# Splitting the joined stage's loop over pairs in two, at a border found on the chip, without loop hints

## The chip, the core and the metric

The kernel runs on one core of a Trainium2 chip. The metric is the device time of one execution in microseconds (us). Engines that matter: TensorE (PE, with its weight loads PEld), VectorE (DVE), ScalarE (ACT), GpSimd (POOL), SyncE (SP, which issues plain DMAs), and the 16 DMA engines. Each engine has a sequencer that takes its instructions in order; waits, register operations, branches and register loads are the sequencer's own and are not counted as busy time of the engine.

## What is computed

A graph block on 12500 nodes with 64 features and 200000 edges (`src`, `dst`, sorted by `dst`; destinations crowd at low numbers, as the square of a uniform draw):

```python
h = relu(layernorm(x))                      # first network: three graph convolutions
src1, dst1 = edges + self loops
norm = dinv[src1] * dinv[dst1]              # dinv = 1/sqrt(in-degree with the loop)
for W, b in three layers:
    h = segment_sum((h @ W)[src1] * norm, dst1) + b      # relu after the first two
x = x + h
h = relu(layernorm(x))                      # second network: one message layer
msg = (h @ W_pre.T + b_pre)[src] * (edge_attr @ W_rad.T + b_rad)
x = x + silu(segment_sum(msg, dst) @ W_post.T + b_post)
```

## The kernel before

Nodes are cut into 98 windows of 128. The first 48 windows (the head: 6144 nodes, into which most edges go) are treated as a dense matrix of edge counts, from source to destination; the tail's edges are gathered row by row and summed by one-hot products.

**Preparation.** DVE finds from `dst`, for each sub of 8 destination nodes, in which tile of 128 edges its edges begin and how many tiles they touch beyond the first two (its *extras*). Both numbers go to `sub_table` (line 993 writes the last of them and sets `sub_ready`). It also finds, with the block numbers `block_no` and `block_min` in a corner of `sumT`, the first edge block that belongs to the tail, and writes `mode` (lines 939 to 955). Layer norm and the first projection follow on DVE, ACT and PE.

**The joined stage** (`build_and_first_layer`) builds the counts and at once runs the first layer. It is one loop over 24 pairs of head windows on each engine, `long_loop(eng, 0, PAIRS)`, a `Fori` with `hint_back_edge=True`, which emits a prefetch hint at the loop's top. A pair has two windows (h = 0, 1) of 16 subs: 32 subs in 4 slots (j) of 8.

- DVE, `subs` (lines 1081 to 1100): per sub one tile of source hots (`tile_hots`, line 721) and two joint hots (`joint_hot`, line 1012), into one of 4 buffer sets; it waits for the set with `main_used`. Before every fourth sub it loads 8 registers for the next four subs (line 1087): four first tiles, four counts of extras. Then, under `dve.If(n > 0)` (line 1094), one source hot and one joint hot for each extra tile, in a loop over two and an odd one. After each 8 subs: the dense result of the pair before (`take_dense`, lines 779 to 784), a sum of found edges, and, `If(i < at.rounds)` (line 1127), an edge block: 8 hots (line 715), the sum of the block before (line 753), and a look whether the block is wide (line 757).
- PE, `sub_product` (lines 1459 to 1481): per sub 2 x 2 products for the counts (line 1432), under `pe.If(n > 0)` the extras'; then a step of 7 dense products of the window before (line 1439), in 14 of 16 subs; in the other two a small mark (line 1448). After 8 subs the edge block's 8 products (line 1311), if due.
- ACT evicts each sub's counts as 8-bit numbers (line 608); SP writes a finished window's counts (1568 KB) to DRAM (line 439), for the second and third layer; POOL gathers rows for the edge blocks (line 526).

The edge blocks last for `at.rounds` pairs: 15 of the 24 with these inputs. The order on each engine is the program's; semaphores tie them together.

**After it:** two passes with dense windows (lines 1331 and 1311), the last pass over all 49 rounds of edge blocks (gathers on POOL), and the closing. Their loops on DVE and PE (lines 819 and 1368) are `long_loop`s too. A pass REDO (skipped here by a branch at line 813) stands ready for edges that the counts could not hold.

Of the kernel before, what the change touches and what calls it, by code (L numbers as in the profile page):

```python
# [26 lines left out]
I32 = mybir.dt.int32  # L27
ALU = mybir.AluOpType
# [42 lines left out]
assert BLOCKS % SLOTS == 0 and SUB * WINDOWS <= STRIDE and (P // SUB) % SETS == 0 and WINDOWS % GROUP == 0 and GROUPS % 2 == 0 and HEAD % 2 == 0 and P // SUB // SETS == 4  # L71
assert DENSE_STEP * (TURNS - QUIET_TURNS) == WINDOWS
# [12 lines left out]
def gnn_program(nc, x, src, dst, radial, W1, b1, W2, b2, W3, b3, W_pre, b_pre, W_rad, b_rad, W_post, b_post, out):  # L85
    ctx = ExitStack()
    with ctx:
# [102 lines left out]
        block_no = sumT[0:1, 4 * SUBS:4 * SUBS + BLOCKS]  # L190
        block_min = sumT[0:1, 4 * SUBS + BLOCKS:4 * SUBS + 2 * BLOCKS]
# [10 lines left out]
        mode_f = sbuf("mode_f", [1, 8])  # L202
        mode = sbuf("mode", [1, 8], I32)
# [185 lines left out]

        def long_loop(eng, first, end):  # L390
            return nc.Fori(first, end, engines=[eng.engine], hint_back_edge=True)
# [169 lines left out]
        def _(act):  # L561
# [55 lines left out]
            with long_loop(act, 0, PAIRS) as i:  # L617
                for h in range(2):
                    act.wait_ge(counts_written[h], i * 16 + 16)
                    act.wait_ge(found_kept, i * 2 + (h + 1))  # L620
                    act.wait_ge(dense_ready, i * 2 + (h + 1))
                    for t in range(TURNS):
                        evict(i, h, t)
                        if t % (TURNS // 2) == TURNS // 2 - 1:
                            j = 2 * h + t // (TURNS // 2)
                            with act.If(i < at.rounds - 1):
                                act.wait_ge(gathered[j], at.gathers(i))
                                stage_rows(at, i + 1, j)
# [46 lines left out]
        def _(dve):  # L675
# [126 lines left out]
            def edge_pass(p):  # L802
# [10 lines left out]
                with dve.If(at.rounds > 0) if p == REDO else nullcontext():  # L813
# [5 lines left out]
                    with long_loop(dve, 0, at.rounds) as i:  # L819
# [122 lines left out]
            then(nc.vector.tensor_tensor(block_min, block_min, block_no, ALU.add))  # L942
            settle()
# [47 lines left out]
            then(nc.vector.tensor_copy(sub_i, sub_tmp))  # L991
            settle()
# [87 lines left out]
            def subs(s4):  # L1080
                for a in range(SETS):
                    sub = s4 * SETS + a
                    t0 = counted(tile_regs[a], EDGES // P)
                    n = counted(more_regs[a], TILES // EXTRA)
                    if a == SETS - 1:

                        dve.load(tile_regs + more_regs, sub_table[0:1, bass.ds((s4 + 1) * (2 * SETS), 2 * SETS)])  # L1087

                    dve.wait_ge(main_used, s4 * SETS + (a + 1))
                    tile_hots(src_main[a], iota_main, src_rem[:, bass.ds(t0, MAIN)])  # L1090
                    for k in range(MAIN):
                        made = joint_hot(joint_main[a][k], sub, t0 + k)
                    made.then_inc(main_ready, 1)
                    with dve.If(n > 0):  # L1094
                        with dve.If(n > 1):
                            with dve.Fori(0, n >> 1) as m2:
                                for b in range(2):
                                    extra_hots(b, sub, extra_tile(t0, m2 * 2 + b))
                        with dve.If((n & 1) > 0):
                            extra_hots(0, sub, extra_tile(t0, n - 1))  # L1100
# [7 lines left out]
            def build_and_first_layer():  # L1108
                dve.wait_ge(table_written, 16 * GROUPS)
                at = Pass(dve, FUSED)  # L1110
                with long_loop(dve, 0, PAIRS) as i:
                    for j in range(SLOTS):
                        h = j // 2
                        for q in range(2):
                            subs(i * (2 * P // SUB // SETS) + (j * 2 + q))
# [11 lines left out]
                        with dve.If(i < at.rounds):  # L1127
                            whole_block(at, i, j)
                            if j:
                                add_sum(at, i, j - 1, D)  # L1130
                            add_more(at, i, j, ps_more_fused[j % 2])
                keep_found(PAIRS - 1, 1)
# [135 lines left out]
        def _(pe):  # L1268
# [88 lines left out]
            def edge_pass(p):  # L1357
# [9 lines left out]
                with pe.If(at.rounds > 0) if p == REDO else nullcontext():  # L1367
                    with long_loop(pe, 0, at.rounds) as i:
# [90 lines left out]
            def sub_product(i, h, turn):  # L1459
                a = turn % SETS  # L1460
                n = nc.s_assert_within(pe.snap(more_regs[a]), 0, TILES // EXTRA,
                                       skip_runtime_bounds_check_because="it was made from a count of edges")
                if a == SETS - 1:

                    pe.load(more_regs, sub_table[0:1, bass.ds(i * (4 * TURNS) + ((h * TURNS + turn + 1) * 2 + SETS), SETS)])
# [8 lines left out]
                with pe.If(n > 0):  # L1474
                    with pe.If(n > 1):
                        with pe.Fori(0, n >> 1):
                            for b in range(2):
                                extra_tiles(to, b)
                    with pe.If((n & 1) > 0):
                        extra_tiles(to, 0)  # L1480

            def build_and_first_layer():
                at = Pass(pe, FUSED)
                with long_loop(pe, 0, PAIRS) as i:
                    for j in range(SLOTS):
                        h = j // 2
                        for u in range(TURNS // 2):
                            turn = j % 2 * (TURNS // 2) + u
                            sub_product(i, h, turn)
# [95 lines left out]
```

## Time and profile before

| | us |
|---|---|
| median of 3 runs | 5701.43 (5699.8 to 5711.88) |
| the profiled execution, its own time | 5699.94 |
| its span, first to last instruction | 5698.1 |
| preparation, layer norm, first projection (to 399.7) | 399.7 |
| joined stage, pairs 0 to 11 (399.7 to 1473.9) | 1074.2 |
| joined stage, pairs 12 to 14 (1473.9 to 1660.0) | 186.1 |
| joined stage, pairs 15 to 23 (1660.0 to 2075.0) | 415.0 |
| the rest (2075.0 to the end) | 3623.1 |

Over the whole span PE is busy 73%, DVE 49%, ACT 16%, POOL 52%. These shares mix stages with different limits; only the joined stage's own views bear on the change. A stretch is cut where DVE's loop over pairs begins anew. "Idle before, released by" in a view names what came last before an instruction; an engine that stands still without a wait is marked "issue".

### The profile page before, as it was taken

How to read it: one execution, taken by the hardware profiler on the slowest of the kernel's cores; microseconds unless marked ns; L12 is line 12 of the kernel's file. 1: busy time of each engine (PE TensorE's matmuls, PEld its weight loads, DVE VectorE, ACT ScalarE, POOL GpSimd, SP SyncE). 2: the span in 40 equal slices, each digit the busy share in tenths (PEclk: the TensorE clock that was granted, in tenths of full speed). 3: DMA queues.
4: the chain of work that ended last, by engine and by line, in shares of the span. 5: the costliest groups of instructions: out<-in, count | busy, mean ns of one | idle time of the engine just before them, and what ended most of it. 6: DMA issues, size and time to landing. Idle time of an engine off the chain costs nothing.

```text
span 5698.1 us, 106474 instructions
## 1 busy us (share of the span) xinstructions
PE 4139.7 (73%) x30110; PEld 3388.3 (59%) x30111; DVE 2780.1 (49%) x7948; ACT 893.0 (16%) x2156; POOL 2945.8 (52%) x3033
## 2 busy tenths in 40 slices
PE   4647777878888888999589994466666666666665
PEld 3522344556656667999479983355555555555554
DVE  7978777777777773222332223422222222222325
ACT  0011223444456640000100000100000000000002
POOL 0011234444520005777457774377777777777772
PEclk9979999999999988999689996666666666666665
DMA  1000111122221114554145542122222222222221
GB/s 36 0 28 16 33 45 59 58 64 62 69 65 75 70 53 148 179 177 149 23 152 180 180 141 42 46 46 46 46 46 48 46 46 46 46 47 47 46 46 32
DMA packets 158091, 397.27 MB, mean 70 GB/s; under 512 B 67788, under 2 KB 81164, under 8 KB 139348
## 3 DMA queue, kind: packets, MB, share of 16 engines
q1 hardware_dynamic: 61524, 295.75, 14.7%
q0 software_dynamic: 96256, 98.76, 9.0%
q14 instruction: 285, 2.33, 0.1%
q8 instruction: 26, 0.43, 0.0%
HBM read 301.18 MB, written 93.12 MB: 69 GB/s over the span
## 4 chain that ended last, share of the span: by engine, by line
PE 30%; POOL 28%; issue 25%; DVE 10%; DVEq 6%; DMA 1%; SPq 0%; POOLq 0%; ACT 0%; ACTq 0%
POOL rows_flat L526 28%; PE ps L1331 13%; PE ps L1432 6%; PE ps L1311 6%; DVE sumT L1012 4%; PE ps L1439 3%; DVE stage_fn L721 1%; PE ps L1303 1%; DVE hot L715 1%; DVEq L1087 1%; DVEq L721 1%; DVE hot L1258 1%; DVEq L1012 1%; DVEq L750 0%; DVEq L1094 0%
## 5 line engine op out<-in xcount | busy, mean ns | idle before, releaser
L526 POOL DMA_INDIRECT rows_flat<-table,row_stage x3008 | 2897.8, 963 | 1686.6 <-issue 1569.5
L1311 PE MATMUL ps<-hot,msg_flat 128*64 128x160 f32 x3136 | 813.6, 447 | 708.7 <-DVE msg_flat L833 708.7
L1311 PEld LDWEIGHTS ps<-hot,msg_flat 128*64 128x64 f32 x3136 | 652.1, 216 | 825.9 <-issue 722.1
L1432 PE MATMUL ps<-sumT,stage_fn 128*128 128x392 f16 x3848 | 843.4, 342 | 286.0 <-issue 181.8
L1012 DVE TENSOR_SCALAR sumT<-stage_fn,sub_start,sumT 128x784 f16<-128x784 f16 x1924 | 866.5, 484 | 0.1
L715 DVE TENSOR_SCALAR hot<-iota,dst_rel 128x160 f32<-128x160 f32 x3008 | 704.6, 305 | 269.1 <-issue 220.0
L1331 PE MATMUL ps<-wide,ring 128*128 128x192 bf16 x9408 | 792.8, 246 | 0.0
L608 ACT ACTIVATE ring<-ps 128x784 fp8e4<-128x784 f32 x768 | 632.2, 823 | 984.9 <-PE ps L1439 648.4
L1331 PEld LDWEIGHTS ps<-wide,ring 128*128 128x128 fp8e4 x9408 | 771.2, 98 | 21.6 <-issue 21.6
L1432 PEld LDWEIGHTS ps<-sumT,stage_fn 128*128 128x128 f16 x3848 | 332.0, 100 | 598.3 <-issue 332.4
L1311 PE MATMUL ps<-hot,rows_flat 128*64 128x160 f32 x2880 | 483.9, 327 | 218.4 <-DMA rows_flat<-table,row_stage 96.1
L833 DVE TENSOR_TENSOR msg_flat<-rows_flat,ps 128x512 f32<-128x512 f32 x196 | 134.7, 687 | 992.7 <-DMA rows_flat<-table,row_stage 976.4
L1311 PEld LDWEIGHTS ps<-hot,rows_flat 128*64 128x64 f32 x2880 | 413.6, 150 | 269.0 <-issue 171.8
L721 DVE TENSOR_TENSOR stage_fn<-stage_fn,src_rem 128x256 f16<-128x256 f16 (+1 forms) x1156 | 385.9, 334 | 359.4 <-issue 253.2
L599 ACT COPY row_stage<-row_i 128x8 int32 x376 | 73.2, 196 | 3066.2 <-DVE sumT L753 3060.3
L1439 PE MATMUL ps<-wide,ring 128*128 128x192 bf16 x4704 | 500.9, 247 | 6.2 <-issue 3.3
L1375 PEld LDWEIGHTS ps<-w_rad,ring 51*128 51x128 f32 x3136 | 444.1, 223 | 59.9 <-issue 59.9
L1439 PEld LDWEIGHTS ps<-wide,ring 128*128 128x128 fp8e4 x4704 | 408.1, 98 | 111.0 <-issue 27.1
L1375 PE MATMUL ps<-w_rad,ring 51*128 51x64 f32 x3136 | 473.4, 311 | 0.2 <-issue 0.2
L753 DVE TENSOR_TENSOR sumT<-sumT,ps 64x160 f32 x376 | 118.0, 314 | 544.7 <-PE ps L1311 366.3
L780 DVE TENSOR_REDUCE dense_sum<-ps 128x64 f32<-128x192 f32 x144 | 51.2, 355 | 559.2 <-PE ps L1331 558.5
L1406 PE MATMUL ps<-hot 128*128 128x98 bf16 x1568 | 163.4, 278 | 106.3 <-DVE hot L725 106.3
(155 smaller groups left out, 1700.7 us busy)
## 6 DMA issues: line engine op xcount, KB each, us to landing
ring<-counts SPq DMA_DIRECT2D x96, 1568.0 KB
counts<-ring SPq DMA_DIRECT2D x48, 1568.0 KB, 5.8
rows_flat<-table,row_stage POOLq DMA_INDIRECT x3008
ring<-in_radial SPq DMA_DIRECT2D x196, 200.0 KB
table<-node SPq DMA_DIRECT2D x56, 224.0 KB, 1.9
out<-node SPq DMA_DIRECT2D x13, 224.0 KB
ring<-in_dst SPq DMA_DIRECT2D x1, 784.0 KB
ring<-in_src SPq DMA_DIRECT2D x1, 784.0 KB
```

The costliest lines, as they stand in the source:

```text
L526: nc.gpsimd.indirect_dma_start(out=rows[:, j, k * D:(k + 1) * D], out_offset=None, in_=table[:, :], in_offset=bass.IndirectOffsetOnAxis(ap ...
L608: nc.scalar.activation(to, of, ACT.Identity, scale=float(UNIT), saturate=True, accum_out=found_ring[:, h, t:t + 1]).then_inc(sub_copied, 1)
L715: one = nc.vector.tensor_scalar(to[:, k, :], columns, rel[:, bass.ds(tile0 + k, 1)], None, ALU.is_equal)
L721: return nc.vector.tensor_tensor(to, columns, of.unsqueeze(1).to_broadcast(to.shape), ALU.is_equal)
L833: nc.vector.tensor_tensor(msg[:, j % 2, :], rows[:, j, :], ps_filt[:, j % 2, :], ALU.mult).then_inc(msg_ready, 1)
L1012: return nc.vector.tensor_scalar(to, iota_joint, sub_start[:, bass.ds(sub, 1)], joint_of[:, bass.ds(t, 1)], ALU.add, ALU.is_equal)
L1311: s = nc.tensor.matmul(to, of, mats[:, k, :], start=(k == 0), stop=(k == BLOCK_TILES - 1))
L1331: d = nc.tensor.matmul(ps_dense[:, h, :], count_ring[:, h, q, :], parts[:, q, :], start=(q == 0), stop=(q == WINDOWS - 1))
L1375: f = nc.tensor.matmul(ps_filt[:, j % 2, k * D:(k + 1) * D], radial_sb[:, j, k * P:(k + 1) * P], w_rad[:, :], start=True, stop=True)
L1406: d = nc.tensor.matmul(ps_deg, rem_hot[:, a, k // 2, :, k % 2], win_hot[:, a, k // 2, :, k % 2], start=(first and k == 0), stop=(last and ...
L1432: m = nc.tensor.matmul(to[:, c, :], sources[:, :, k], joint[k][:, c * (JOINT // 2):(c + 1) * (JOINT // 2)], start=first, stop=True, skip_g ...
L1439: d = nc.tensor.matmul(ps_dense[:, h, :], count_ring[:, h, q, :], parts[:, q, :], start=(q == 0), stop=(q == WINDOWS - 1))
```

## The change

The loop over pairs becomes two on DVE and PE. The border `split` is the number of the last pair with any extras, plus one: the preparation takes the maximum of the extras over each pair's 32 subs, turns it into 0 or 1, multiplies by the pair's number plus one, and takes the maximum over pairs. It goes to `mode[8]`, and both engines load it. Pairs below it run the body as it was; pairs from it on run a body without the extras: no counts of extras in registers (DVE loads 4 registers in place of 8, PE none) and no branch on them. In PE's first body the outer branch `n > 0` is dropped; two inner branches remain. ACT's loop stays one. `long_loop` goes, with the hints of all loops that used it (ACT, DVE, PE, edge passes included). The block numbers move by 64 words in `sumT`, behind another buffer that overlapped the first 64 of them.

```diff
-        block_no = sumT[0:1, 4 * SUBS:4 * SUBS + BLOCKS]
-        block_min = sumT[0:1, 4 * SUBS + BLOCKS:4 * SUBS + 2 * BLOCKS]
+        block_no = sumT[0:1, 2 * TILES:2 * TILES + BLOCKS]
+        block_min = sumT[0:1, 2 * TILES + BLOCKS:2 * TILES + 2 * BLOCKS]
...
+        pair_most = sbuf("pair_most", [1, 2, PAIRS])
...
-        def long_loop(eng, first, end):
-            return nc.Fori(first, end, engines=[eng.engine], hint_back_edge=True)
...
-            with long_loop(act, 0, PAIRS) as i:
+            with act.Fori(0, PAIRS) as i:
...
-                    with long_loop(dve, 0, at.rounds) as i:
+                    with dve.Fori(0, at.rounds) as i:
...
+            then(nc.vector.tensor_scalar(pair_most[:, 1, :], block_no[:, 0:PAIRS], 1.0, None, ALU.add))
             settle()
             then(nc.vector.tensor_reduce(mode_f[:, 7:8], block_min, AX.X, ALU.min))
...
             then(nc.vector.tensor_copy(sub_i, sub_tmp))
+            then(nc.vector.tensor_reduce(pair_most[:, 0, :], sub_tmp.rearrange("a (i k) -> a i k", k=2 * TURNS),
+                                         AX.X, ALU.max))
+            settle()
+            then(nc.vector.tensor_scalar(pair_most[:, 0, :], pair_most[:, 0, :], 0.0, None, ALU.is_gt))
+            settle()
+            then(nc.vector.tensor_tensor(pair_most[:, 0, :], pair_most[:, 0, :], pair_most[:, 1, :], ALU.mult))
+            settle()
+            then(nc.vector.tensor_reduce(mode_f[:, 8:9], pair_most[:, 0, :], AX.X, ALU.max))
+            settle()
+            then(nc.vector.tensor_copy(mode[:, 8:9], mode_f[:, 8:9]))
             settle()
             nc.vector.tensor_single_scalar(sub_more, sets_of(sub_i), EXTRA.bit_length() - 1,
...
-            def subs(s4):
+            def subs(s4, with_extras):
                 for a in range(SETS):
                     sub = s4 * SETS + a
                     t0 = counted(tile_regs[a], EDGES // P)
-                    n = counted(more_regs[a], TILES // EXTRA)
+                    if with_extras:
+                        n = counted(more_regs[a], TILES // EXTRA)
                     if a == SETS - 1:
 
-                        dve.load(tile_regs + more_regs, sub_table[0:1, bass.ds((s4 + 1) * (2 * SETS), 2 * SETS)])
+                        regs = tile_regs + more_regs if with_extras else tile_regs
+                        dve.load(regs, sub_table[0:1, bass.ds((s4 + 1) * (2 * SETS), len(regs))])
...
                     made.then_inc(main_ready, 1)
+                    if not with_extras:
+                        continue
                     with dve.If(n > 0):
...
-                with long_loop(dve, 0, PAIRS) as i:
+                def pair_of_tiles(i, with_extras):
...
+                split = dve.value_load(mode[0:1, 8:9], min_val=0, max_val=PAIRS)
+                with dve.If(split > 0):
+                    with dve.Fori(0, split) as i:
+                        pair_of_tiles(i, True)
+                with dve.If(split < PAIRS):
+                    with dve.Fori(split, PAIRS) as i:
+                        pair_of_tiles(i, False)
...
-            def sub_product(i, h, turn):
+            def sub_product(i, h, turn, with_extras):
...
-                if a == SETS - 1:
+                if a == SETS - 1 and with_extras:
 
                     pe.load(more_regs, sub_table[0:1, bass.ds(i * (4 * TURNS) + ((h * TURNS + turn + 1) * 2 + SETS), SETS)])
...
                 m.then_inc(main_used, 1)
-                with pe.If(n > 0):
-                    with pe.If(n > 1):
-                        with pe.Fori(0, n >> 1):
-                            for b in range(2):
-                                extra_tiles(to, b)
-                    with pe.If((n & 1) > 0):
-                        extra_tiles(to, 0)
+                if not with_extras:
+                    return
+                with pe.If(n > 1):
+                    with pe.Fori(0, n >> 1):
+                        for b in range(2):
+                            extra_tiles(to, b)
+                with pe.If((n & 1) > 0):
+                    extra_tiles(to, 0)
...
+                split = pe.value_load(mode[0:1, 8:9], min_val=0, max_val=PAIRS)
+                with pe.If(split > 0):
+                    with pe.Fori(0, split) as i:
+                        pair_of_tiles(i, True)
+                with pe.If(split < PAIRS):
+                    with pe.Fori(split, PAIRS) as i:
+                        pair_of_tiles(i, False)
```

## Rows read from the trace of the kernel before

**Rows 1.** Busy time in stretches: stretch, length, engines' busy us (instructions), clock, DMA

```profile
core 0: us, PE busy (x) PEld busy (x) DVE busy (x) ACT busy (x) POOL busy (x), PEclk, DMA share, GB/s
...
399.70:1473.90 1074.20, 818.64 (x5480) 506.94 (x5480) 797.78 (x2426) 355.18 (x816) 412.05 (x403) 0.94 0.16 49
...
1660.00:2075.00 415.00, 356.61 (x2953) 260.28 (x2954) 329.18 (x920) 263.08 (x576) 0.00 (x0) 0.98 0.16 68
```

**Rows 2.** The same view of two single pairs: one with edge blocks, one without

```profile
1536.80:1598.50 61.70, 50.20 (x392) 37.76 (x392) 45.82 (x138) 29.59 (x68) 33.82 (x32) 0.94 0.22 71
...
1706.90:1752.40 45.50, 38.85 (x328) 28.59 (x328) 36.65 (x102) 29.18 (x64) 0.00 (x0) 1.00 0.18 73
```

**Rows 3.** Waits from 1660 to 2028.8: total us, times, longest

```profile
DVE stage_fn L721 <- issue: 38.0, 34, 7.2
DVE stage_fn L721 <- PE ps L1432: 37.3, 65, 1.6
...
PE ps L1432 <- DVE sumT L1012: 12.8, 22, 1.3
```

**Rows 4.** Line 721 from 1474 to 2075, DVE's sequencer: ns min/median/max, first, last start

```profile
L721 DVEq FUSED_REGOPS  x384: 46/53/59, 1474.2 to 2071.3; - x192
```

**Rows 5.** DVE's instructions in order, 1766 to 1784.7: start, length, [idle before]

```profile
1768.48 0.42 DVE L721 TENSOR_TENSOR stage_fn<-stage_fn,src_rem 128x256 f16<-128x256 f16 x1 [0.32 <-PE ps L1432]
...
1774.75 0.43 DVE L721 TENSOR_TENSOR stage_fn<-stage_fn,src_rem 128x256 f16<-128x256 f16 x1 [0.47 <-PE ps L1432]
...
1775.88 0.29 DVE L721 TENSOR_TENSOR stage_fn<-stage_fn,src_rem 128x256 f16<-128x256 f16 x1
...
1776.87 0.42 DVE L721 TENSOR_TENSOR stage_fn<-stage_fn,src_rem 128x256 f16<-128x256 f16 x1
...
1779.21 0.43 DVE L721 TENSOR_TENSOR stage_fn<-stage_fn,src_rem 128x256 f16<-128x256 f16 x1 [1.13 <-PE ps L1432]
```

**Rows 6.** Single lines, sequencers: loads of 8, 4 and 1 registers; the extras' branch

```profile
L1087 DVEq TENSOR_LOAD <-sub_table x192: 599/608/1948, 456.8 to 2070.6; - x192
...
L1465 PEldq TENSOR_LOAD <-sub_table x192: 328/332/947, 457.6 to 2071.7; - x192
...
L757 DVEq TENSOR_LOAD <-more x376: 297/306/897, 494.2 to 5603.7; - x188
...
L1094 DVEq COMPARE_BRANCH  x768: 92/116/147, 400.5 to 2071.7; - x192
```

**Rows 7.** DVE in order, behind two jumps back: without and with edge blocks

```profile
1752.86 0.43 DVE L721 TENSOR_TENSOR stage_fn<-stage_fn,src_rem 128x256 f16<-128x256 f16 x1 [3.01 <-issue]
...
1598.90 0.42 DVE L721 TENSOR_TENSOR stage_fn<-stage_fn,src_rem 128x256 f16<-128x256 f16 x1 [7.09 <-issue]
```

**Rows 8.** SP's issues in order, near the same two jumps

```profile
1752.31 0.33 SPq L439 DMA_DIRECT2D counts<-ring  x1
...
1592.01 0.33 SPq L439 DMA_DIRECT2D counts<-ring  x1
```

**Rows 9.** DMA queues: packets, MB, share; in 1592.9:1596.6, 1660:2028.8, 399.7:615

```profile
q1 hardware_dynamic: 119, 1.49, 100.9%
...
q14 instruction: 88, 0.72, 0.6%
...
q8 instruction: 6, 0.10, 0.2%
```

**Rows 10.** Single lines, DVE's sequencer: a jump back; the branch past the redo pass

```profile
L1111 DVEq COMPARE_BRANCH  x1: 75/75/75, 1750.1 to 1750.1; - x1
...
L1111 DVEq BRANCH_PREFETCH_HINT  x1: 44/44/44, 1752.4 to 1752.4; - x1
...
L813 DVEq COMPARE_BRANCH  x1: 63/63/63, 2088.3 to 2088.3; - x1
...
L847 DVEq DRAIN  x4: 17/49/166, 2091.1 to 5609.2; - x4
```

**Rows 11.** Line 1024, in DVE's extras: first and last start

```profile
L1024 DVEq ALU_OP  x146: 45/45/45, 446.0 to 1462.5; - x146
```

**Rows 12.** By line and shape: an operation on one partition

```profile
L979 DVE TENSOR_TENSOR sumT<-sumT 1x768 f32<-1x768 f32 x1 | 0.9, 947 | 0.0
```

More of the change, by code:

```diff
@@ L71 @@
 assert BLOCKS % SLOTS == 0 and SUB * WINDOWS <= STRIDE and (P // SUB) % SETS == 0 and WINDOWS % GROUP == 0 and GROUPS % 2 == 0 and HEAD % 2 == 0 and P // SUB // SETS == 4
+assert 4 * SUBS <= 2 * TILES and 2 * TILES + 2 * BLOCKS <= (SETS * MAIN + 2 * EXTRA) * JOINT // 2
 assert DENSE_STEP * (TURNS - QUIET_TURNS) == WINDOWS
@@ L201, in gnn_program @@
         check = sbuf("check", [P, 2])
-        mode_f = sbuf("mode_f", [1, 8])
-        mode = sbuf("mode", [1, 8], I32)
+        mode_f = sbuf("mode_f", [1, 10])
+        mode = sbuf("mode", [1, 10], I32)
+        pair_most = sbuf("pair_most", [1, 2, PAIRS])
         deg = sbuf("deg", [P, WINDOWS])
@@ L1114, in build_and_first_layer @@
                         for q in range(2):
-                            subs(i * (2 * P // SUB // SETS) + (j * 2 + q))
+                            subs(i * (2 * P // SUB // SETS) + (j * 2 + q), with_extras)
                         if j == 0:
@@ L1367, in edge_pass @@
                 with pe.If(at.rounds > 0) if p == REDO else nullcontext():
-                    with long_loop(pe, 0, at.rounds) as i:
+                    with pe.Fori(0, at.rounds) as i:
                         for j in range(SLOTS):
@@ L1457, in _ @@
             more_regs = [pe.alloc_register(f"pe_more{a}") for a in range(SETS)]
-            def sub_product(i, h, turn):
+            def sub_product(i, h, turn, with_extras):
                 a = turn % SETS
-                n = nc.s_assert_within(pe.snap(more_regs[a]), 0, TILES // EXTRA,
+                n = None if not with_extras else nc.s_assert_within(pe.snap(more_regs[a]), 0, TILES // EXTRA,
                                        skip_runtime_bounds_check_because="it was made from a count of edges")
-                if a == SETS - 1:
+                if a == SETS - 1 and with_extras:
                     pe.load(more_regs, sub_table[0:1, bass.ds(i * (4 * TURNS) + ((h * TURNS + turn + 1) * 2 + SETS), SETS)])
@@ L1473, in sub_product, with pair_of_tiles @@
                 m.then_inc(main_used, 1)
-                with pe.If(n > 0):
-                    with pe.If(n > 1):
-                        with pe.Fori(0, n >> 1):
-                            for b in range(2):
-                                extra_tiles(to, b)
-                    with pe.If((n & 1) > 0):
-                        extra_tiles(to, 0)
+                if not with_extras:
[6 more added lines that the diff above has]
+                    extra_tiles(to, 0)
             def build_and_first_layer():
                 at = Pass(pe, FUSED)
-                with long_loop(pe, 0, PAIRS) as i:
+                def pair_of_tiles(i, with_extras):
                     for j in range(SLOTS):
@@ L1488, in build_and_first_layer @@
                             turn = j % 2 * (TURNS // 2) + u
-                            sub_product(i, h, turn)
+                            sub_product(i, h, turn, with_extras)
                             if turn < QUIET_TURNS:
```

## The prediction

> **What bounds the kernel now.** I read the stages first. The joined stage fills two stretches: pairs 0 to 14, whose late rounds still have an edge block of 1024 edges per slot, and pairs 15 to 23, which have none; the latter take 415.0 us for 9 pairs, 46.1 each [rows 1]. The stretches are cut at the top of DVE's loop. Extra tiles stop early: the last one starts at 1462.5, in the twelfth pair, so the border found on the chip should be 12 [rows 11]. The second loop then runs pairs 12 to 14 (61.7 us each, with edge blocks) and 15 to 23 (45.5 for the one shown) [rows 2].
>
> Next, who waits. In pairs 15 to 22 the view of waits names PE for 37.3 us of DVE's idle time ahead of the tile hots (line 721) [rows 3]. That is a label, not a wait: the 384 waits of that line from pair 12 on last 59 ns at most [rows 4]. DVE never waits for a free buffer, so it sets the pace; PE waits for DVE, and is busy 38.9 of 45.5 us [rows 2, 3]. What DVE stops sending in pairs 12 to 23 is on the path.
>
> Then DVE's own rhythm. Three operations make one sub. When nothing holds the sequencer up, the next hots start 0.99 us after the last (1775.88 to 1776.87); often it is 1.13 (1774.75 to 1775.88) [rows 5]. Every fourth sub has a register load, with 0.32 us of idle engine behind it, or 1.13 us when a counts write is under way [rows 5]. 32 subs by 0.99 are 31.7 us of a 46.1 us pair; the rest is loads, branches, dense results and the jump back.
>
> The jump back costs 3.0 us of idle DVE in a pair without edge blocks and 7.1 in one with them [rows 7]. In the first case the counts write is issued after the jump (1752.31), in the second just before it (1592.01) [rows 8], and from 1592.9 to 1596.6 the write has all 16 DMA engines to itself [rows 9]: the code for the loop's top comes behind it. DVE fetches 88 pieces of 8 KB in 8 pairs, its whole body every time; PE (queue q8) fetches 6 during pair 0 and then none [rows 9].
>
> **The change part by part.** *Register load, pairs 12 to 23.* DVE loads 4 registers for 8. Eight take 608 ns; one takes 306 on DVE and four take 332 on PE [rows 6], so four on DVE lie between 306 and 332: 0.28 us less. That nearly closes the plain gap of 0.32; eight loads a pair, six plain: 6 x 0.3 = 1.8 us. Of the two under a write I take 0.4 to 1.1 us each off, 1.5 together.
>
> *The branch on the extras* goes too: 116 ns of sequencer per sub [rows 6], and the register copy that feeds it. It hides behind the 0.99 us of engine work where that is what limits, and shows as the 1.13 of about every second plain sub: 24 x 0.14 / 2 = 1.7 us a pair at most, none at least. I take 1.4, since the two spacings alternate in the rows. The sequencer also gets ahead before the dense results and the skipped edge block: 0 to 1 us, I take 0.6. Together 1.8 + 1.5 + 1.4 + 0.6 = 5.3 us a pair, bounds 2.2 (the loads' 8 x 0.28 alone) and 6.2. A late pair would take 40.8 us, above PE's 38.9; an edge pair 56.4, above PE's 50.2 [rows 2]. PE is late next, but not yet. 12 pairs x 5.3 = 64 us.
>
> The Trainium skill, Advanced Engine Details and Errata (Engine Queue Depths), gives VectorE a queue of 8 instructions. By it the sequencer could run two subs ahead once the branch is gone, all loads would hide, and the sum would be at the 6.2 bound, 11 us lower; the rows show no such lead while the branch is there.
>
> *PE, second loop:* no load of the extras' counts (332 ns [rows 6]) and no branch. PE waits for DVE, so this is worth nothing by itself. *PE, first loop:* a sub without extras passes two branches where it passed one, a sub with extras one fewer. The cover is PE's wait for DVE; over 1074.2 us PE is busy 818.6 [rows 1]. Without that cover it would be some 0.2 us for half of 384 subs, 40 us; I take nothing.
>
> *Preparation.* One reduction over 768 elements on one partition (another operation on such a row takes 947 ns [rows 12]) and five on 24 elements or one, each between nothing and the same; I take 0.2 each, with its wait, as they have a thirtieth of the elements. About 2 us, at most 5.7, all on DVE ahead of the layer norm, nothing beside it. Loading the border and two loop starts: about 1 us. Sum +3. The moved block numbers cost nothing: the same write at another address, on POOL, in DVE's first wait.
>
> *The passage between the loops* takes one jump back out (7.1 us idle at most) and falls through into code that follows. I take -3; bounds 0 and -7.
>
> *No hints.* The hint takes 44 ns, once a pair [rows 10]. Does it spare anything? With it DVE still stands 2.3 us from branch (1750.1) to hint (1752.4) [rows 10]. The nearest unhinted miss is the skipped redo pass: branch at 2088.3, next instruction at 2091.1, 2.75 us [rows 10]. So removal costs between -0.05 and +0.5 us on each of 22 remaining jumps, -1 to +11 us; I take +1, nearer to the hinted row, because the stall there already is a whole fetch. The edge passes' loops lose their hints too; they are bounded by POOL's gathers or PE's dense windows, not by DVE. PE's joined loop is resident [rows 9], and ACT is busy for 29.2 of 45.5 us [rows 2].
>
> Sum: -64 + 3 - 3 + 1 = -63 us. The profiled execution took 5699.9 (span 5698.1), 1.5 below the median of 5701.4. 5701.4 - 63 = 5638.
>
> **The rivals.** *A, only the loads count.* The sequencer's other time proves to be hidden, or ACT and PE hold DVE back once it is faster. For: PE's floor is 2 us away. Against: the 59 ns waits. 12 x 2.2 = 26 us, with +1 of the rest: 5676.
>
> *B, the second loop stays in DVE's instruction memory.* Its body loses the extras' code, which by the source is two thirds or more of each sub's, so 11 pieces become 4 or 5 (my estimate from rows 9). If they all fit, its 11 jumps back cost nothing. Late pairs fall only to PE's floor, about 39.4 with its own jump, 1.4 us x 9; edge pairs gain 6 us x 3: 30 us more, 5608. For: PE's loop of 6 pieces or more is resident. Against: DVE fetches everything every time now, and nothing in the trace shows how much it holds.
>
> The Trainium skill, Runtime: NRT & Kernel Launch (Instruction fetch mechanics), says the memory is a FIFO of 512 instructions on engines other than PE, and that a taken branch to code outside the current window waits for a fetch. By that rule a body of four or five pieces with the one prefetched behind it would not fit, so splitting the loop spares no stall at its end; the trace agrees as far as the 11 pieces a pair go, no run shows the size. It speaks for the forecast and against B.
>
> *C, slower: the unhinted jump back costs more.* Place: DVE's 22 jumps. If, without the hint, the fetch of the loop's top waits for the one that runs on past the loop's end, each costs one more fetch; in the first loop both come behind a counts write. Price: the step from 3.0 to 7.1 us [rows 7], 4.1 x 11 in the first loop and 2.75 x 11 in the second, 75 us: 5713. It decides from 63 / 22 = 2.9 us a jump. Against: with the hint the stall is already a full fetch long.
>
> *D, it doesn't do what it says:* the border comes out as 24 (an extra counted in the last pair, or wrong block numbers), the second loop never runs, and 3 us of preparation remain: 5704. Against: the last extra at 1462.5.
>
> **How the numbers follow.** Forecast 0.58, A 0.17, B 0.12, C 0.09, D 0.04. A measurement of this kernel tells about 0.2%, 11 us, from no change. The forecast, B and nearly all of A are faster by more: 0.84. D and a weak end of A are within it: 0.07. C is slower: 0.09. The range leaves out C and D (0.13) and the far end of B: 5605 to 5688; its lower end is B, its upper one the weak end of A.
>
> **What would show it.** Pairs 15 to 23 should fall from 415 to about 367 us (9 x 5.3 less), the three before them by 16, and pairs 0 to 11 stay at 1074. DVE's load at line 1087 should show two medians, near 0.6 and 0.32. Hots should follow each other every 0.99 us in the second loop, with no load gap. The fetches of queue q14 should fall from 11 a pair to 5 or 6 in the second loop; none there would mean B. A stall at the jump back above 2.8 us in a late pair, or one above 6 us in the first loop, would mean C. Waits of line 721 above 59 ns in the second loop would mean that PE took over.

## The result, and the profile after

The changed kernel takes 5533.5 us (median of 4 runs, 5532.3 to 5534.2), 5700.6 before beside it (4 runs): a ratio of 0.9704 [0.9687, 0.9721]. Forecast were 5638 and 5605 to 5688. It is faster, as forecast, but the gain is 167 us in place of 63, and the time lies 72 us below the range.

Stages by DVE's first tile hot of a pair; the last one ends where DVE clears `sumT` behind the loop, 4.6 us behind the cut of [rows 1]. "Stall" is DVE's idle time ahead of the first hot of a pair, summed over the pairs that follow one of the stage's jumps.

| us | before | after | difference |
|---|---|---|---|
| ahead of pair 0 | 400.2 | 402.2 | +2.0 |
| pairs 0 to 11 | 1074.1 | 993.2 | -80.9 |
| of it stalls (12 jumps) | 84.8 | 71.5 | -13.3 |
| pairs 12 to 14 | 186.2 | 155.7 | -30.5 |
| of it stalls (3 jumps) | 21.9 | 11.2 | -10.7 |
| pairs 15 to 23 | 419.2 | 364.5 | -54.7 |
| behind it | 3618.5 | 3615.3 | -3.2 |
| span | 5698.1 | 5530.9 | -167.2 |

The last stage needs no reading: it runs from 3615 to 3626 us over all kernels below. Half of the gain lies in pairs 0 to 11, which were forecast to stay at 1074.

Busy time in stretches of the kernel after, as [rows 1, 2]: stretch, length, engines, clock, DMA. The last two are one pair with edge blocks and one without.

```profile
core 0: us, PE busy (x) PEld busy (x) DVE busy (x) ACT busy (x) POOL busy (x), PEclk, DMA share, GB/s
399.70:1395.40 995.70, 794.38 (x5474) 497.24 (x5475) 786.19 (x2427) 354.74 (x816) 413.42 (x401) 0.95 0.17 53
1395.40:1551.10 155.70, 144.33 (x1185) 111.75 (x1182) 132.87 (x415) 88.12 (x200) 86.36 (x80) 1.00 0.26 83
1551.10:1910.00 358.90, 342.62 (x2929) 256.52 (x2930) 319.03 (x919) 260.02 (x571) 0.00 (x0) 1.00 0.19 81
1447.40:1499.40 52.00, 47.74 (x392) 36.98 (x392) 44.60 (x139) 29.49 (x68) 34.96 (x33) 1.00 0.25 81
1632.00:1672.00 40.00, 38.48 (x331) 28.78 (x329) 35.58 (x103) 29.29 (x66) 0.00 (x0) 1.00 0.20 82
```

DVE does the same work in the first stretch as before (786 us of busy time for 798), in 78 us less: what went is mostly time between its operations. In a late pair PE is busy 38.48 of 40.0 us; before it was 38.85 of 45.5.

Single lines of DVE's sequencer after, as [rows 6, 10]: count, ns least/median/most, first and last start. L1108 is the extras' branch (first loop only now), L757 the look whether a block is wide, L1099 the register load, L1149 and L1152 the two jumps back.

```profile
L1108 DVEq COMPARE_BRANCH  x384: 43/56/78, 402.6 to 1390.8; - x192
...
L757 DVEq COMPARE_BRANCH  x376: 56/56/83, 495.0 to 5437.7; - x188
...
L1099 DVEq TENSOR_LOAD <-sub_table x192: 340/602/1959, 457.8 to 1906.6; - x192
...
L1149 DVEq COMPARE_BRANCH  x12: 61/66/80, 604.3 to 1394.9; - x12
...
L1152 DVEq COMPARE_BRANCH  x12: 59/66/66, 1443.4 to 1908.3; - x12
```

Two things here. The two loops run 12 pairs each, so the border is 12. And a branch that took 116 ns [rows 6] takes 56 ns, in pairs whose body on DVE is the same as before. In the order of the sequencer's records, the instruction behind an extras' branch that skips follows 194 ns after its start (median) in place of 373, that behind one not taken after 74 in place of 133. The load has two prices: a median of 606 ns in the first loop and 345 in the second.

The kernel before shows the same split between branches of a loop without a hint (L910, in the preparation) and with one (L758, the wide blocks):

```profile
L910 DVEq COMPARE_BRANCH  x98: 50/56/63, 49.9 to 267.8; - x98
...
L758 DVEq COMPARE_BRANCH  x376: 124/128/170, 494.9 to 5604.3; - x188
```

Waits in seven late pairs after (1592 to 1872), DVE's and PE's, as [rows 3]: total us, times, longest.

```profile
DVE stage_fn L720 <- PE ps L1454: 18.4, 9, 2.9
DVE stage_fn L720 <- issue: 14.1, 13, 3.1
...
PE ps L1454 <- issue: 6.9, 21, 0.6
PE ps L1454 <- ACT ring L607: 2.6, 7, 0.4
PE ps L1454 <- DVE sumT L1022: 1.8, 7, 0.3
```

DVE's sequencer at line 720 (721 before), 1400 to 1872, as [rows 4]:

```profile
L720 DVEq FUSED_REGOPS  x346: 46/53/53, 1400.9 to 1871.9; - x173
```

The first row is a label, no wait for PE: six of its nine times, 16.7 of 18.4 us, are the stall at the jump back, where PE had released the buffer set 3.4 us or more before DVE's operation began. PE's idle time is 11.3 us in seven pairs, 1.6 a pair. In the kernel before, one row alone was 41.9 us in eight pairs:

```profile
PE ps L1432 <- issue: 41.9, 29, 6.8
```

That DVE's sequencer still spends at most 53 ns at line 720 doesn't say that it never waits: the record doesn't hold the wait. The wait is the pause ahead of the record, and no view lists it; it comes out of the trace's semaphore records. In pairs 16 to 22 after, 112 of the 224 records of line 720 start 0.03 to 0.04 us behind PE's release of their buffer set; the sequencer had done with the record ahead and stood for it, at most 0.73 us at a time, 8.0 us a pair. In the same pairs before, every set had been released when the sequencer came to it. So PE sets the pace of the late pairs now, except behind the jump back and behind the dense result, where PE spends most of its 1.6 us waiting for DVE. TensorE's granted clock isn't the reason: it is 1.00, the upper of its two levels, in these pairs of e3 below too, where a late pair takes 43.4 us.

Jumps back after: DVE's first hot of pairs 3, 11, 12 and 13 with the idle time ahead, as [rows 7].

```profile
806.29 0.29 DVE L720 TENSOR_TENSOR stage_fn<-stage_fn,src_rem 128x256 f16<-128x256 f16 x1 [7.70 <-issue]
...
1338.06 0.29 DVE L720 TENSOR_TENSOR stage_fn<-stage_fn,src_rem 128x256 f16<-128x256 f16 x1 [3.96 <-issue]
...
1395.39 0.43 DVE L720 TENSOR_TENSOR stage_fn<-stage_fn,src_rem 128x256 f16<-128x256 f16 x1 [1.57 <-issue]
...
1447.34 0.43 DVE L720 TENSOR_TENSOR stage_fn<-stage_fn,src_rem 128x256 f16<-128x256 f16 x1 [3.75 <-issue]
```

SP's issues of the counts write near the first three, as [rows 8]:

```profile
798.37 0.33 SPq L438 DMA_DIRECT2D counts<-ring  x1
...
1335.40 0.33 SPq L438 DMA_DIRECT2D counts<-ring  x1
...
1394.98 0.33 SPq L438 DMA_DIRECT2D counts<-ring  x1
```

At pair 3 the write was issued 1.4 us before DVE's branch ended (799.76): by the packets of q14 the second piece behind the branch is fetched after 4.2 us, when the write is nearly through, and DVE stands 7.7 us. At pair 11 the branch ended at 1334.9, half a microsecond ahead of the write, the same piece is fetched after 0.9 us, and DVE stands 4.0. At 1395.39 DVE falls out of the first loop into the second: 1.57, though a write was issued at 1394.98. The jump at 1447.34 stands 3.75.

Instruction fetches after, as [rows 9]: queue q14 (DVE) in one late pair, q8 (PE) from 399.7 to 1100.

```profile
q14 instruction: 6, 0.05, 0.4%
...
q8 instruction: 63, 1.03, 0.6%
```

DVE fetches 6 pieces a pair in its second loop, 11 before. PE, which fetched its loop once, fetches its first loop anew in every pair (8 or 9 pieces); the second it fetches once.

### The profile page after: what moved, and what is told of

It is laid out like the page before. It is cut to its first block, busy times and chain, and to the rows that moved or that the text cites. A ratio compares the mean times of both kernels' runs of the same rounds, so it can differ in the third digit from the quotient of the medians.

```text
span 5530.9 us, 105494 instructions
## 1 busy us (share of the span) xinstructions
PE 4092.0 (74%) x30110; PEld 3369.8 (61%) x30111; DVE 2755.2 (50%) x7954; ACT 892.0 (16%) x2156; POOL 2953.0 (53%) x3033
## 4 chain that ended last, share of the span: by engine, by line
PE 31%; POOL 29%; issue 24%; DVE 9%; DVEq 4%; DMA 1%; SPq 0%; POOLq 0%; ACT 0%; ACTq 0%
POOL rows_flat L525 29%; PE ps L1353 13%; PE ps L1454 7%; PE ps L1333 6%; PE ps L1461 4%; DVE sumT L1022 3%; DVE stage_fn L720 1%; PE ps L1325 1%; DVE hot L714 1%; DVE hot L1280 1%; DVEq L1099 1%; DVEq L720 1%; DVEq L1022 1%; DVEq L749 0%; DVE node L1079 0%
## 5 line engine op out<-in xcount | busy, mean ns | idle before, releaser
L1454 PE MATMUL ps<-sumT,stage_fn 128*128 128x392 f16 x3848 | 821.7, 338 | 191.5 <-DVE sumT L1022 115.8
L1333 PE MATMUL ps<-hot,rows_flat 128*64 128x160 f32 x2880 | 470.7, 321 | 190.9 <-DMA rows_flat<-table,row_stage 96.0
L1461 PEld LDWEIGHTS ps<-wide,ring 128*128 128x128 fp8e4 x4704 | 402.8, 98 | 118.3 <-issue 40.8
L779 DVE TENSOR_REDUCE dense_sum<-ps 128x64 f32<-128x192 f32 x144 | 50.9, 353 | 576.5 <-PE ps L1353 576.0
```

The costliest lines, as they stand in the source:

```text
L1333: s = nc.tensor.matmul(to, of, mats[:, k, :], start=(k == 0), stop=(k == BLOCK_TILES - 1))
L1454: m = nc.tensor.matmul(to[:, c, :], sources[:, :, k], joint[k][:, c * (JOINT // 2):(c + 1) * (JOINT // 2)], start=first, stop=True, skip_g ...
L1461: d = nc.tensor.matmul(ps_dense[:, h, :], count_ring[:, h, q, :], parts[:, q, :], start=(q == 0), stop=(q == WINDOWS - 1))
```

## The experiments

Theory 1: on DVE the hint makes every compare-and-branch in its loop slower, about 60 ns for the branch itself; DVE sets the pace in pairs 0 to 11, so this is where their gain comes from. Theory 2: it is PE's dropped outer branch. For the second loop: is it the load, the branch, or PE? For the stalls: is it the write? Times are medians of 4 runs, of 10 for e7 and e12; each ratio is to runs of the kernel before beside it.

| kernel | us | ratio to before | pairs 0-11 | their stalls | 12-14 | 15-23 |
|---|---|---|---|---|---|---|
| before | 5700.6 to 5714.2 | 1 | 1074.1 | 84.8 | 186.2 | 419.2 |
| after | 5533.5 | 0.9704 [0.9687, 0.9721] | 993.2 | 71.5 | 155.7 | 364.5 |
| e1_no_hints | 5609.7 | 0.9834 [0.9818, 0.9850] | 1008.3 | 84.3 | 173.9 | 403.2 |
| e2_split_hints | 5589.0 | 0.9795 [0.9778, 0.9811] | 1038.8 | 48.6 | 158.4 | 362.6 |
| e3_dve_no_hint | 5603.1 | 0.9820 [0.9803, 0.9836] | 1014.2 | 86.0 | 174.6 | 395.2 |
| e4_split_pe_hint | 5534.3 | 0.9702 [0.9686, 0.9718] | 989.0 | 72.7 | 155.8 | 364.8 |
| e5_held_write | 5661.0 | 0.9918 [0.9898, 0.9939] | 1039.3 | 46.9 | 177.5 | 417.1 |
| e6_split_held_write | 5515.6 | 0.9665 [0.9645, 0.9685] | 968.8 | 49.9 | 155.3 | 364.4 |
| e7_pe_one_branch | 5701.3 | 0.9983 [0.9972, 0.9994] | 1073.7 | 83.1 | 184.0 | 417.6 |
| e8_split_load8 | 5539.1 | 0.9705 [0.9685, 0.9725] | 988.5 | 71.9 | 155.9 | 364.5 |
| e9_split_branch | 5540.5 | 0.9703 [0.9686, 0.9719] | 990.4 | 72.4 | 160.1 | 367.3 |
| e10_split_dve_full | 5560.7 | 0.9736 [0.9720, 0.9753] | 995.8 | 70.7 | 166.5 | 381.2 |
| e11_more_branch | 5917.7 | 1.0363 [1.0345, 1.0380] | 1153.4 | 27.8 | 208.6 | 534.2 |
| e12_no_hint_more_branch | 5715.0 | 1.0014 [1.0004, 1.0024] | 1049.8 | 80.9 | 188.7 | 457.9 |

**The hints.** Four kernels take the hints and the split apart.

e1_no_hints, the kernel before with all hints out:

```diff
-            return nc.Fori(first, end, engines=[eng.engine], hint_back_edge=True)
+            return nc.Fori(first, end, engines=[eng.engine])
```

> The kernel before with its loop hints alone taken out (ACT, DVE, PE); one loop over the pairs as before. Theory 1 (branches): inside a hinted loop DVE's compare-branch takes 116 ns against 56 elsewhere, and 365 against 190 ns pass from a taken one to the next instruction; some 32 to 60 branches a pair make 5 to 8 us, so pairs 0 to 11 fall from 1074 to 985-1005 us, pairs 15 to 23 from 419 to 365-385, the whole to 5540-5580 us. Theory 2 (PE's outer branch on the extras, which the change dropped from the first loop, held the early pairs up): pairs 0 to 11 stay at 1074 and the whole at 5690-5710 us. On PE both allow that its loop no longer stays in its instruction memory; theory 1 expects fetches on queue q8 in every pair, as in the changed kernel.

e2_split_hints, the changed kernel with `long_loop` and its hints back on every loop (ACT, both loops of DVE and PE, the edge passes):

> The changed kernel with the hints of all its loops put back, both loops over pairs among them. Theory 1 (the hint slows DVE's branches): pairs 0 to 11 return to 1060-1080 us, pairs 12 to 23 keep the gain of the shorter body, the whole 5625-5650 us, which is what was forecast for the split alone. Theory 2 (PE's outer branch): pairs 0 to 11 stay near 993 us, the whole at 5540-5560.

e3_dve_no_hint, the kernel before with the hints out on DVE alone:

```diff
-            return nc.Fori(first, end, engines=[eng.engine], hint_back_edge=True)
+            return nc.Fori(first, end, engines=[eng.engine], hint_back_edge=eng is not nc.vector)
```

> The kernel before with the hints taken out on DVE alone; ACT and PE keep theirs. Theory 1: DVE's branches fall to 56 ns as in the run without any hints, and PE fetches its loop once (6 or 7 pieces on q8 during the stage) and jumps back at once, so it is faster than the run without any hints by 1 to 5 us a pair: 5490-5560 us. A rival on PE (it is the code's place and not the hint that makes PE fetch again): both runs agree within 10 us.

e4_split_pe_hint, the changed kernel with the hints back on PE's loops alone:

> The changed kernel with PE's hints put back (both joined loops, edge passes); DVE and ACT without. In the changed kernel PE stands 6 to 7.5 us at the jump back of the first loop, behind fetches, and DVE waits for it. If the hint is what keeps PE's code resident: 6 or 7 fetches on q8 in the first loop instead of some 100, jump back under 0.3 us, pairs 0 to 11 from 993 to 945-975, the whole 5485-5515 us. If it is the place of the code: as the changed kernel, 5525-5540 us, fetches in every pair.

Taking out DVE's hint alone is worth 1.8% (e3); with all hints out it is 1.7% (e1), so those of PE and ACT give nothing in sum (in e3, which keeps them, pairs 15 to 23 take 8.0 us less than in e1, pairs 0 to 11 5.9 more). The sizes missed: e1 and e3 lie 30 and 43 us above their ranges, e2 36 below its own, by shorter stalls; e4 keeps PE's code resident, as expected, and gains nothing by it. In e3 the extras' branch shows the price that it has in the changed kernel, everything else being as before:

```profile
L1094 DVEq COMPARE_BRANCH  x768: 43/56/78, 401.0 to 1977.4; - x192
```

Without their stalls pairs 0 to 11 take 989.3 us before, 990.2 in e2, 928.2 in e3, 923.9 in e1, 921.7 after. The step is there when DVE's hint goes and not otherwise: 61 to 69 us, 5 to 6 a pair. PE's hint matters to its fetches (61 in e1, 6 in e3 and e4, from 399.7 to 1100), not to the time of the changed kernel: e4 and after agree.

e7_pe_one_branch, the kernel before with only PE's outer branch taken out:

```diff
-                with pe.If(n > 0):
-                    with pe.If(n > 1):
+                with pe.If(n > 1):
...
-                    with pe.If((n & 1) > 0):
+                with pe.If((n & 1) > 0):
```

> The kernel before with PE's outer branch on the extras taken out, nothing else. If that outer branch on PE was worth time in pairs 0 to 11 (the rival for the changed kernel's gain there), they fall below 1050 and the time below 5680. Theory: DVE sets the pace there, and nothing changes: 5695 to 5705.

Pairs 0 to 11 stay at 1073.7: theory 2 falls as long as DVE has its hint. Without it too: e1 and the changed kernel, both without hints, differ in that branch, and outside the stalls their pairs 0 to 11 take 923.9 and 921.7 us.

**One branch more.** e11_more_branch and e12_no_hint_more_branch add the same never-taken body to every sub, the first to the kernel before, the second to e3:

```diff
                     made.then_inc(main_ready, 1)
+                    with dve.If(n > TILES // EXTRA - 1):
+                        dve.reg_mov(spare, 0)
                     with dve.If(n > 0):
```

> The kernel before with one more branch per sub on DVE, on the same register, that always skips one register move; the loop has its hint. Theory: a skipping branch in a hinted loop takes 116 ns and the next instruction comes 365 ns after it, 32 in a pair: 11.7 us a pair at most, 24 pairs, 280 us at most; as DVE sets the pace, more than half of it shows: 5850 to 5980. Rival (the branches hide, and the hint costs time by something else, as its fetch): under 40 us, below 5740.

> The same further branch per sub in the kernel before without DVE's hints (5603 without the branch). Theory: unhinted the next instruction comes 190 ns after a skipping branch: 6.1 us a pair at most, 146 in all at most, about half of what it adds in the hinted loop: 5660 to 5750. Rival: it adds the same with the hint and without.

The added branch by its own line, in e11:

```profile
L1095 DVEq COMPARE_BRANCH  x768: 116/124/157, 400.8 to 2289.0; - x192
```

and in e12:

```profile
L1095 DVEq COMPARE_BRANCH  x768: 56/56/78, 400.8 to 2089.2; - x192
```

With the hint it costs 213.5 us (5917.7 against 5704.2 for before beside it), without it 111.9 (5715.0 against 5603.1 of e3): 1.9 times as much. The next instruction follows after 366 ns in e11 and 194 in e12. That these have the same ratio is chance: e11 also has 69 us less of stalls at the jumps than before. Without stalls the 24 pairs take 286 us more in e11 and 109 more in e12, 0.37 and 0.14 us a branch: with the hint all of the 366 ns is on the path, without it about three quarters of the 194. A late pair goes from 45.9 to 59.0 us in the one, 0.41 us a branch, and from 43.4 to 50.9 in the other, 0.24 us. So branches lie on the path, and the hint sets their price. In the late pairs the two differ by some 0.17 us a branch; on the 32 extras' branches that a pair has anyway that is 5.6 us, and e3 gained 5.1 a pair in pairs 0 to 11 without stalls, 3.2 in pairs 15 to 23, so this gives the order of the gain and no more. Theory 1 holds.

**The second loop.** e8_split_load8 loads eight registers in DVE's second loop, e9_split_branch keeps the branch there, e10_split_dve_full both; PE's second loop is as changed.

e8 and e10:

```diff
-                        regs = tile_regs + more_regs if with_extras else tile_regs
+                        regs = tile_regs + more_regs
```

e9 and e10:

```diff
-                    if with_extras:
-                        n = counted(more_regs[a], TILES // EXTRA)
+                    n = counted(more_regs[a], TILES // EXTRA)
...
-                    if not with_extras:
-                        continue
```

> The changed kernel, but DVE's second loop loads eight registers in place of four, as the first does (the extra four are not used). By the trace of the changed kernel a load of eight takes 608 ns and one of four 345 ns, eight times a pair: 2.1 us a pair if DVE sets the pace there, 12 pairs: 25 us, about 5558, pairs 15 to 23 at 383. If PE has taken over in the second loop: under 8 us, below 5541.

> The changed kernel, but DVE's second loop keeps the branch on the extras and their code (never run there); it still loads four registers, and PE's second loop is as changed. It prices the branch by itself. Theory: with eight loads in the second loop nothing was lost (pairs 15 to 23 at 364.5), because PE sets the pace at 40.0 us a late pair; with the branch (56 ns unhinted, 190 to the next instruction when taken) DVE's code comes to 11 pieces again and DVE sets the pace: late pairs 42 to 43, pairs 15 to 23 at 380 to 390, time about 5560. Rival: the branch hides like the loads, 40.0 and 5534; then the gain of the second loop lies on PE's side, in its dropped load and branch.

> The changed kernel with DVE's second loop as the first one is, branch and eight loads, while PE's second loop is as changed. Theory: branch and loads together take DVE to the 43.4 us a late pair of the kernel before without DVE's hint, 395 in pairs 15 to 23, 5570 to 5580; more than the two by themselves add, since only with the branch does the sequencer have no lead in which the load hides. Rival: PE's dropped load and branch are what counts: 5534 as changed.

Eight loads cost nothing: e8's late pairs take 40.0 us like those after. Its load by its own line is back at the full price in both loops:

```profile
L1099 DVEq TENSOR_LOAD <-sub_table x192: 594/604/1980, 457.1 to 1902.6; - x192
```

Its waits in seven late pairs (1587.9 to 1868): PE waits no more than after. DVE's row, 18.4 after, is a label here too; what the loads use up is the time for which DVE's sequencer stands for PE, 5.6 us a pair in place of 8.0.

```profile
DVE stage_fn L720 <- PE ps L1454: 21.3, 20, 2.1
...
PE ps L1454 <- issue: 6.9, 21, 0.6
```

The branch by itself costs nothing in a late pair either (39.9), against what I expected of e9, though its code makes DVE fetch 11 pieces a pair again; 4.4 us go in pairs 12 to 14, and 2.8 in the stage behind, by its first and its last pair. Only both together show: 41.7 us a late pair, 27.5 us in pairs 12 to 23, and PE waits again in e10 (1606.8 to 1899, seven pairs):

```profile
PE ps L1451 <- issue: 17.3, 28, 1.3
```

This is the picture of an engine with slack: DVE can lose either in a late pair without PE noticing, but not both. Of the 8.0 us a pair for which its sequencer stands for PE after, 5.6 are left in e8, 1.2 in e9 and 0.1 in e10. e10 is still 1.7 us a late pair under e3 (43.4), whose second half has the same body on DVE. The two differ in PE's load and branch, in the loop's place and in PE's and ACT's hints; which of these it is was not taken apart. Of the 1.7 us some 1.0 is a shorter stall (2.5 for 3.5).

**The counts write.** e5_held_write (on before) and e6_split_held_write (on after) start the second counts write of a pair one sub later, when DVE has jumped; the last pair is written as it was:

```diff
-            with sp.Fori(0, PAIRS) as i:
+            def write_counts(i, later):
                 for h in range(2):
-                    sp.wait_ge(sub_copied, i * (2 * TURNS) + ((h + 1) * TURNS + 2))
+                    sp.wait_ge(sub_copied, i * (2 * TURNS) + ((h + 1) * TURNS + 2 + h * later))
...
+            with sp.Fori(0, PAIRS - 1) as i:
+                write_counts(i, 1)
+            write_counts(PAIRS - 1, 0)
```

> The kernel before, but SP starts a finished pair's second counts write one sub later: when the first sub of the next pair is evicted, by which time DVE has jumped back. Theory: the 4 us by which DVE's stall at the jump back is longer in pairs with edge blocks (6.6 to 7.5 us against 2.95) is its instruction fetch queued behind the 1.6 MB write. Then the gaps ahead of pairs 1 to 15 fall to about 3 us, some 15 x 4 = 60 us go, and the time is about 5640. Rival a: the stall is longer because the body with edge blocks lies further apart in memory: nothing changes, 5700. Rival b: the write then collides with the next fetch inside the pair, and the wait stands there instead: gaps about 3, time over 5680.

> The changed kernel with the same delay of the second counts write. Theory: only pairs 1 to 7 (gaps about 7.5 us) still lose 4 us to the write; from pair 8 on DVE already jumps ahead of it. So about 7 x 4 = 28 us go: about 5505; pairs 12 to 23 as in the changed kernel (155.7 and 364.5). Rival a: 5533. Rival b: the wait moves to a later fetch in the pair, over 5525.

In e5 the stalls of pairs 1 to 15 fall to 3.9 us, as here at pair 13, with SP's write behind the jump:

```profile
1498.37 0.43 DVE L725 TENSOR_TENSOR stage_fn<-stage_fn,src_rem 128x256 f16<-128x256 f16 x1 [3.90 <-issue]
...
1501.83 0.33 SPq L439 DMA_DIRECT2D counts<-ring  x1
```

The three stages fall by 46 us (15 stalls by some 3.2 are 48), less than the 60 expected, since 3.9 and not 3.0 is what remains in a pair with edge blocks. Without stalls pairs 0 to 11 are nearly as before (992.4 against 989.3): at most 3 us come back elsewhere. e6 shows the same on the changed kernel: pairs 0 to 11 fall by another 24 us, pairs 12 to 23 stay, as expected; the time, 5515.6, is 11 us above the expectation and the lowest of all: 0.9665 of before. That is 18 us under the changed kernel, 22 by the two ratios to the runs of before beside each.

## Why the prediction was wrong, point by point

**The step that failed: "No hints", +1 us with bounds of -1 and +11.** I asked of the hint only what its prefetch spares at the jump back, and took the bounds from jumps. I didn't ask what it does to the other branches of its loop. It makes each of them take 116 ns in place of 56, and the instruction behind a skipped body come some 180 ns later. Measured on the kernel before, DVE's hint alone costs 1.8%, 100 us (e3); of it, by the profiled executions, 60 in pairs 0 to 11, 12 in 12 to 14, 24 in 15 to 23. The rows on record had the sign: the extras' branch at 116 [rows 6] and the branch past the redo pass at 63 [rows 10] are the same instruction, one in a hinted loop and one in no hinted loop. I read the second for the gap behind it and never set the two side by side. After the split, where the second loop has few branches left, the removal on DVE and ACT still gives 55 us (e2 to e4, 5589.0 to 5534.3), 50 of it in pairs 0 to 11, although the stalls there grow by 24.

**A second term was put too low: the stalls at the jumps.** The hint is 56 of the 104 us by which the sum missed. The other 48 are there with all hints in place: e2 takes 5589.0, where the sum without its last term gives 5637, and that too lies below the range. Outside the stalls e2's pairs 12 to 23 gain 62 us for 64 forecast, so the body was priced well. All its stalls together shrink by 58, for which the sum had the passage's -3: I took the other jumps to cost what they did, though a DVE that arrives at another time meets the write, and its own fetch, otherwise. Why they shrink by 36 in pairs 0 to 11 stays open, as said below.

**Pairs 0 to 11, forecast unchanged:** -80.9. Without stalls it is -67.6, nearly all of it the hint (61 in e3, 65 in e1). The other 13 are stalls: the passage at pair 12 (-5.6, forecast -3) and, from pair 8 on, a DVE that jumps before the write is issued or within 0.1 us behind it. The statement that both come behind a write in the first loop was right for seven pairs only.

**Pairs 12 to 23, forecast -64:** -85.2, 12 of it in stalls that I had not in the sum, because I left the write where it was against a faster DVE. The late pairs came out close, 40.0 for 40.8 us, but for another reason. DVE was forecast to set the pace; PE does. That DVE's 37.3 us were a label and not a wait was right for the kernel before (in pairs 16 to 22 its sequencer never stood for PE), but by luck: the reason I gave, that the records at line 721 last 59 ns at most, proves nothing. After, they last 53 at most while the sequencer stands 8.0 us a pair for PE and PE is busy 96% of the late pair. The sign that I gave for a takeover, waits above 59 ns, can't show one. Idle time of PE can: 6.6 us a pair before, 1.6 after. So rival A's mechanism (PE holds DVE back once it is faster) came true, but only behind the whole gain, not in place of half of it. The single terms, 3.3 us for the load and 1.4 for the branch, don't exist by themselves: 0 each in e8 and e9 late pairs, 1.7 both. Two figures in their sums were off without effect: a load of four takes 345 ns, outside 306 to 332, and the terms' upper ends make 6.7 us a pair, not 6.2.

The Trainium skill, Advanced Engine Details and Errata (Engine Queue Depths), gives VectorE a queue of 8 instructions, and the prediction worked out that without the branch all loads would hide. In e8 they do (a late pair of 40.0 us as after); as PE sets the pace there, no run here shows whether the queue is why.

**PE's loops, forecast 0.** In the first loop that held (e7; e1 against after), and its refetching costs nothing that shows (e4). For the second it is open (e10 against e3).

**Preparation** was +3 and measured +2.0. **Rival C** had the right direction: a jump back undisturbed by a write takes DVE's sequencer 2.25 us with the hint (before, pairs 16 on) and about 3.3 without (after), 1.0 more, under the 2.9 from which it decides. Its mechanism is in the packets of q14: with the hint one piece is fetched 0.5 us behind the branch (pair 17 before), without it one at 0.5 and a second at 0.9 (pair 17 after). The second costs 1.0 us, not the full fetch that the price took. **Rival B:** six fetches a pair and stalls of 2.8 us; the second loop isn't resident. The forecast of 5 or 6 fetches held. By the Trainium skill, Runtime: NRT & Kernel Launch (Instruction fetch mechanics), a jump to code outside the window waits for a fetch; the trace agrees (6 pieces in a late pair, and 3.3 us from the branch to the next instruction). **Rival D:** the border is 12.

**Left open:** e2 has shorter stalls in pairs 1 to 12 than before (48.6 for 84.8 us), though its loop has the hint and DVE's work is the same. In pairs 4 and 7 to 11 its fetch starts 0.6 us before the branch ends, and the sequencer stands 1.2 to 1.3 us. In e11, also with the hint, it starts some 3 us before, ahead of the write's packets, and the sequencer stands 0.5 us (pairs 1 to 15). Why there and not in the kernel before was not settled. A hint on the second loop alone, where few branches pay for it (e2's late pairs take 39.4 us, 0.6 less than after), was not tried.

## What to carry to other kernels

Price a loop hint by every branch inside the loop, not by the jump alone: set the same branch instruction in hinted and unhinted loops of one trace side by side before summing. Read who sets the pace from the other engine's idle time and from when the waiting instruction starts behind the release, never from the length of the sequencer's record at the waiting line or from a view's label. When an engine is about to become faster, look again at which bulk transfer its next instruction fetch will meet, and hold that transfer back if it can wait.

## What was not expected of the hardware

- DVE's compare-and-branch takes 50 to 61 ns (medians by line) in loops without the hint and 104 to 128 inside loops with it; the loop's own branch back, 56 to 66 and 69 to 75. A load of eight doesn't change (first loop: 606 and 610 ns).
- One skipped branch per sub costs a DVE that sets the pace 0.41 us with the hint and 0.24 without in a late pair, 0.37 and 0.14 over all pairs without stalls (e11, e12).
- Without the hint PE's branch at the end of its first loop stands 6.9 us (median), with 63 pieces fetched anew in 700 us, at no cost in time (e4 against after). In e1's late pairs it stands 4.4 us; there a pair takes 44.4 us, against 43.4 in e3, which keeps PE's and ACT's hints.
- A counts write issued before the jump makes a stall of 3.9 us one of 6.6 to 7.6 with the hint (e5 and before); issued half a microsecond behind the branch, it adds nothing: 3.96 us at pair 11 after, and 3.95 there in e6, which holds the write back. The write counts only where the fetch comes behind it: in e11 it is issued 2 to 3 us before the branch ends, and the stalls are 2.1 to 2.5 us.
